# Attention's row gathers in blocks of eight, released by ScalarE's activation count

### What is the reference?

```python
h = (x_flat @ W_gat).reshape(M, HEADS, NUM_EXPERTS)
...
e = leaky_relu(a_src[src] + a_dst[dst], negative_slope=0.2)
e_max = segment_max(e, dst, num_segments=M)
ee = exp(e - e_max[dst])
denom = segment_sum(ee, dst, num_segments=M)
alpha = ee / (denom[dst] + 1e-16)
msg = h[src] * alpha[:, :, None]
agg = segment_sum(msg, dst, num_segments=M) ...
...
for ei in range(NUM_EXPERTS):
    g = where(topk_i == ei, w, 0.0).sum(-1)
    hh = gelu(x @ W1[ei] + b1[ei], approximate=False)
    out = out + g[..., None] * (hh @ W2[ei] + b2[ei])
```

### What was edited?

Blocks have eight gathers and there are two buffers, so a round has two blocks and as many rows as before. The lists for four rounds (eight blocks) come with one load, in two buffers taken in turn; the loop and its tail keep a list per block. Block number k (from 3 on) waits for `8 * (k - 2) // 3` finished activations; VectorE's counter `s_pace` is gone, in the loop too.

```diff
-MB = 4
-R3 = 4
+MB = 8
+R3 = 2
+HELD = 4
...
+    LEAD = 3
...
-        gi = sb("gi2", [P, R, MB], I32)
+        gi = sb("gi2", [P, 2, HELD * R, MB], I32)
+        gl = sb("gl2", [P, R, MB], I32)
...
                 for j in range(FIXED):
-                    pool.wait_ge(s_pace, j + 1)
-                    pool.sem_inc(s_go, 1)
+                    if j % HELD == 0:
+                        pool.wait_ge(s_lists[j // HELD % 2], 16 * (j // HELD // 2 + 1))
+                        pool.sem_inc(s_go, 1)
                     for r in range(R):
-                        pool.wait_ge(s_idx[r], 16 * j + 16)
-                        pool.sem_inc(s_go, 1)
+                        k = j * R + r
+                        if k >= LEAD:
+                            pool.wait_ge(s_ge, 8 * (k - LEAD + 1) // 3)
                         if j:
                             pool.wait_ge(s_put[r], 16 * j)
-                            pool.sem_inc(s_go, 1)
-                        rows_of(r)
+                        pool.sem_inc(s_go, 1)
+                        rows_of(r, gi[:, j // HELD % 2, j % HELD * R + r, :])
...
                 with pool.Fori(FIXED, last) as j:
-
-                    pool.wait_ge(s_pace, j + 1)
-                    pool.sem_inc(s_go, 1)
                     for r in range(R):
                         gather(j, r)
...
+                def lists_of(q):
+                    sp.dma_start(gi[:, q % 2, :, :], M["order"][q * HELD * ROUND:(q + 1) * HELD * ROUND, :].rearrange("(k p b) o -> p k (b o)", p=P, b=MB)).then_inc(s_lists[q % 2], 16)
...
+                for q in range(2):
+                    lists_of(q)
                 for r in range(R):
-                    list_of(0, r)
+                    sp.sem_inc(s_idx[r], 16 * FIXED)
+                    list_of(FIXED, r)
...
                 for j in range(FIXED):
                     for r in range(R):
                         store(j, r)
-                        list_of(j + 1, r)
+                    if (j + 1) % HELD == 0 and j + 1 + HELD < FIXED:
+                        lists_of((j + 1) // HELD + 1)
...
-                    dve.sem_inc(s_pace, 1)
```

More of the change, by code:

```diff
@@ L2112, in gat_edges_and_experts @@
     assert AT_OFF < UNITS - 2
+    assert FIXED % HELD == 0
+    LEAD = 3
     with ExitStack() as ctx:
@@ L2158, in gat_edges_and_experts @@
         s_ex = sem("s_ex4")
+        s_lists = [sem(f"s_lists{b}") for b in range(2)]
         s_idx = [sem(f"s_ei{r}") for r in range(R)]
@@ L2163, in gat_edges_and_experts @@
         s_go = sem("s_go4")
-        s_pace = sem("s_pace4")
-        AHEAD = 4
         s_w = [sem(f"s_w4{e}") for e in range(NE)]
@@ L2195, in _, with rows_of @@
                                         base=0, pattern=[[1, P]], channel_multiplier=-1).then_inc(s_const, 1)
-                def rows_of(r):
+                def rows_of(r, at):
                     for b in range(MB):
                         pool.indirect_dma_start(er[:, r, b, :], None, M["row_dram"],
-                                                bass.IndirectOffsetOnAxis(ap=gi[:, r, b:b + 1], axis=0)).then_inc(s_get[r], 16)
+                                                bass.IndirectOffsetOnAxis(ap=at[:, b:b + 1], axis=0)).then_inc(s_get[r], 16)
                 def gather(j, r):
@@ L2207, in gather @@
                     pool.sem_inc(s_go, 1)
-                    rows_of(r)
+                    rows_of(r, gl[:, r, :])
                 for j in range(FIXED):
-                    pool.wait_ge(s_pace, j + 1)
-                    pool.sem_inc(s_go, 1)
+                    if j % HELD == 0:
+                        pool.wait_ge(s_lists[j // HELD % 2], 16 * (j // HELD // 2 + 1))
+                        pool.sem_inc(s_go, 1)
                     for r in range(R):
-                        pool.wait_ge(s_idx[r], 16 * j + 16)
-                        pool.sem_inc(s_go, 1)
+                        k = j * R + r
+                        if k >= LEAD:
+                            pool.wait_ge(s_ge, 8 * (k - LEAD + 1) // 3)
                         if j:
                             pool.wait_ge(s_put[r], 16 * j)
-                            pool.sem_inc(s_go, 1)
-                        rows_of(r)
+                        pool.sem_inc(s_go, 1)
+                        rows_of(r, gi[:, j // HELD % 2, j % HELD * R + r, :])
                 pool.wait_ge(s_most, 1)
@@ L2235, in list_of @@
                 def list_of(j, r):
-                    sp.dma_start(gi[:, r, :], M["order"][bass.ds((j * R + r) * (P * MB), P * MB), :].rearrange("(p b) o -> p (b o)", p=P)).then_inc(s_idx[r], 16)
+                    sp.dma_start(gl[:, r, :], M["order"][bass.ds((j * R + r) * (P * MB), P * MB), :].rearrange("(p b) o -> p (b o)", p=P)).then_inc(s_idx[r], 16)
+                def lists_of(q):
+                    sp.dma_start(gi[:, q % 2, :, :], M["order"][q * HELD * ROUND:(q + 1) * HELD * ROUND, :].rearrange("(k p b) o -> p k (b o)", p=P, b=MB)).then_inc(s_lists[q % 2], 16)
                 def store(j, r):
@@ L2452, in give @@
                     nc.vector.tensor_tensor(eo[:, b, 0:T, :], ps_n[b][:, 0:T, :], b2[:, e, None, :].broadcast_to([P, T, D]), ALU.add).then_inc(s_e, 1)
-                    dve.sem_inc(s_pace, 1)
                 dve.sem_inc(s_e, 2)
-                dve.sem_inc(s_pace, AHEAD)
                 lists()
@@ L2470, in _ @@
                         own_and_last()
-                dve.sem_inc(s_pace, E2 // (R * P * MB))
                 first_sums()
```

### Where does the old version spend its time?

The page is one execution under the profiler, slowest core; times in us unless marked ns, Lnnn a source line. Parts: engine busy times, 40 slices in busy tenths (PEclk is TensorE's granted clock), DMA queues, the critical chain, the costliest instruction groups (busy, mean ns, idle before and its releaser), DMA issues. The chain is left out here.

```text
span 2472.1 us, 30710 instructions
## 1 busy us (share of the span) xinstructions
PE 2049.9 (83%) x10560; PEld 1391.8 (56%) x10560; DVE 1468.1 (59%) x2697; ACT 759.2 (31%) x1269; POOL 1522.3 (62%) x1510
## 2 busy tenths in 40 slices
PE   1499897999999999999989859999999999950037
PEld 1355675555556666655657636666666666640026
DVE  7587676656576666666547853454454444227974
ACT  2244443333433343433434421111111111210025
POOL 0477676567677676666625547777777777764401
PEclk9699998999999999999999959999999999985569
DMA  6965558444444454434433332222222222224627
GB/s 203 322 199 176 168 171 291 151 136 138 125 143 145 141 146 132 144 112 122 121 105 116 114 107 52 52 54 51 52 53 52 51 53 52 60 43 143 209 79 319
DMA packets 255569, 315.55 MB, mean 128 GB/s; under 512 B 83388, under 2 KB 210065, under 8 KB 254387
## 3 DMA queue, kind: packets, MB, share of 16 engines
q0 software_dynamic: 62784, 129.53, 20.0%
q1 hardware_dynamic: 148168, 143.58, 18.6%
q10 hardware_dynamic: 44458, 40.43, 5.0%
HBM read 237.88 MB, written 75.52 MB: 127 GB/s over the span
## 5 line engine op out<-in xcount | busy, mean ns | idle before, releaser
L780 POOL DMA_INDIRECT c_xg<-xb_dram,src x784 | 788.3, 1005 | 351.3 <-issue 231.9
L2199 POOL DMA_INDIRECT er<-row_dram,gi x608 | 575.8, 947 | 187.2 <-issue 180.0
L2288 PE MATMUL ps_em<-zT_all,ew 128*128 128x512 f32 (+1 forms) x832 | 352.4, 576 | 17.9 <-DMA eb_r<-in_eb 15.9
L2298 PE MATMUL ps_en<-ew,hid 128*128 128x256 f32 x1568 | 346.8, 379 | 0.0
L2298 PEld LDWEIGHTS ps_en<-ew,hid 128*128 128x128 f32 x1568 | 298.1, 190 | 59.8 <-issue 22.4
L2328 ACT ACTIVATE hid<-ps_em,eb 128x512 f32<-128x512 f32 (+1 forms) x208 | 137.4, 662 | 580.5 <-PE ps_em L2288 572.2
L2452 DVE TENSOR_TENSOR eo<-ps_en,eb_r 128x1024 f32<-128x1024 f32 (+1 forms) x52 | 60.5, 1163 | 411.7 <-PE ps_en L2298 411.7
L807 PE MATMUL ps_e<-c_we,c_eaT 64*128 64x256 f32 x1568 | 228.9, 412 | 38.7 <-DVE c_xg L1136 33.9
L2288 PEld LDWEIGHTS ps_em<-zT_all,ew 128*128 128x128 f32 x832 | 151.5, 192 | 181.7 <-issue 162.4
L1136 DVE TENSOR_TENSOR c_xg<-ps_e,c_xg 128x1024 f32<-128x1024 f32 x196 | 235.2, 1216 | 10.4 <-DMA c_xg<-xb_dram,src 5.3
L989 ACT ACTIVATE c_xg<-c_xg 128x1024 f32<-128x1024 f32 x196 | 205.0, 1053 | 111.5 <-DVE c_xg L1136 73.9
(11 more groups left out here) (311 smaller groups left out, 2638.3 us busy)
## 6 DMA issues: line engine op xcount, KB each, us to landing
c_eaT<-in_eaT SPq DMA_DIRECT2D x196, 128.0 KB
eo_dram<-eo ACTq DMA_DIRECT2D x48, 512.0 KB
eo<-eo_dram SPq DMA_DIRECT2D x8, 2048.0 KB, 11.8
c_xg<-xb_dram,src POOLq DMA_INDIRECT x784
c_xl<-xn_dram SPq DMA_DIRECT2D x24, 512.0 KB, 5.1
c_xm<-xm_dram SPq DMA_DIRECT2D x24, 512.0 KB, 4.3
erow<-c_none ACTq DMA_DIRECT2D x1, 10240.0 KB
er<-row_dram,gi POOLq DMA_INDIRECT x608
```

Source lines behind the costliest of these rows:

```text
L780: pool.indirect_dma_start(xg[:, k % NB, b, :], None, M["xb_dram"], bass.IndirectOffsetOnAxis(ap=M["src1"][:, k * B + b:k * B + b + 1], axi ...
L2199: pool.indirect_dma_start(er[:, r, b, :], None, M["row_dram"], bass.IndirectOffsetOnAxis(ap=gi[:, r, b:b + 1], axis=0)).then_inc(s_get[r], 16)
L2288: m = pe.matmul(ps_m[n % NM][:, 0:w], w1[:, e, k, c * P:(c + 1) * P], xT[:, k, at], start=(k == 0), stop=(k == KD - 1))
L2298: m = pe.matmul(ps_n[b][:, t, :], hid[:, b, c, t * P:(t + 1) * P], w2[:, e, c, :], start=(c == 0), stop=(c == KE - 1))
```

### What were the times without the change?

| | |
|---|---|
| median of 3 runs | 2474.15 us |
| the profiled execution | 2473.81 us, its span 2472.1 us |
| mean granted clock of TensorE, share of full speed | 0.926 |
| TensorE (PE) busy | 2049.9 us, 83% |
| VectorE (DVE) busy | 1468.1 us, 59% |
| ScalarE (ACT) busy | 759.2 us, 31% |
| GpSimd (POOL) busy | 1522.3 us, 62% |
| row gathers of this stage (L2199) | 608, 575.8 us busy, mean 947 ns, 187.2 us idle before them, 180.0 of it "issue" |
| of experts' matmuls (L2288, L2298) | 352.4 and 346.8 us busy |

### What did the forecast say?

GpSimd's back-to-back row gathers, not TensorE, were taken to set the end of the experts' stage. With nothing from the regrouping and 2 us net at the start, 2474.15 + 2 = 2476 us, range 2471 to 2482.

### Did it help?

New time over old: 1.0026, so close to no change.

The changed kernel takes 2478.63 us, median of 23 runs (2474.98 to 2485.31), the kernel before 2473.05 us beside it (24 runs, 2467.68 to 2477.34). The ratio is 1.0026, 95% interval 1.0019 to 1.0032: slower by about a quarter of a per cent. The profiled execution took 2478.74 us, its span 2477.0.

What follows compares the result with a forecast made beforehand.

Steps and rivals of the forecast that it cites:

- the case to which I had given 0.22: Whole kernel: slower than the kernel before by over 0.2%; chance 0.22, against 0.67 within 0.2% and 0.11 faster.
- What sets the end: Experts' stage: GpSimd's 608 back-to-back gathers, 766.7 us at 1.26 us each, set its end, not TensorE; number and form stay.
- The step that failed: GpSimd's queues in the experts' stage: fewer waits, list loads and stores are off the path, so nothing expected; gap 0.30 us.
- The pace: Wait for ScalarE's activations should not bind: block 10's 21st starts at 1538.20 us, GpSimd comes there at about 1558.
- Two buffers leave a gather ten microseconds to land and be stored: Experts' gathers: two buffers of eight leave ten microseconds to land and be stored; the last store follows its gather by 2 us.
- The start: Stage's start: 2048 small list packets ahead of the weights cost 1.4 to 6.7 us by bounds; taken as 2 us net.
- The wait for a store behind the weights: Block 2 at the stage's start waits for a store behind the weights, where before it waited until 1478.37 for a list.
- The strongest way to slower: Stage's start: small packets at the upper bound and block 2 waiting for all, 6 us, giving 2480 us; slower case 0.22.

### Why was the prediction right in its range and wrong in its likeliest case?

I forecast 2476 us with a range of 2471 to 2482, and 0.67 for no change beyond 0.2%. Measured were 2478.63 us, inside the range, and a ratio of 1.0026 (1.0019 to 1.0032): slower by slightly more than 0.2%, the case to which I had given 0.22.

**The main cause.** The end of the experts' stage follows GpSimd's 608th and last row gather; in the changed kernel the experts are done 34 us before it. With the change, five of these gathers, one in 112, have 1.93 to 2.00 us in front of them instead of 0.30, together 8.36 us more on the path that sets the end. They come with the number of semaphores on which the gathers' landings are counted: two buffers have two, where the four buffers of the kernel before had four. With two semaphores to each buffer and all else of the change kept, the pauses vanished and the kernel took 2473.79 us, 1.0005 of the kernel before (0.9995 to 1.0015). With four buffers of eight (each block held back until the store two blocks before it had landed, and GpSimd's all-reduce moved behind the gathers), the pauses were absent with four semaphores (2466.69 us, 0.9979 of the kernel before) and back at the same five gathers with two (2476.47 us, 1.0024).

**What sets the end: right.** I read from the trace that GpSimd's back-to-back gathers, not TensorE, close the stage, and that their number and their own duration stay. Both held: 608 gathers, 946 against 947 ns each.

**The step that failed: I expected nothing from the regrouping, and kept 0.30 us as the gap of every gather.** Fewer waits, list loads and stores were to take work only from queues off this path, and the gap inside a block and at its border was the same 0.30 us before. So the sum had no term for blocks and buffers, and what they did was the larger part of the loss: blocks of eight in two buffers, put alone into the kernel before with its old lists and its old pace, gave 2477.73 us (1.0023) and the five pauses.

**The pace: right.** The changed kernel holds a block until ScalarE has finished a certain number of activations. I held that this count comes about 20 us before GpSimd asks for it. Without this wait the kernel took 2479.27 us, with the same pauses; the count costs nothing.

**Two buffers leave a gather ten microseconds to land and be stored: right, and no reason for the pauses.** No gather of the changed kernel waited for a store for more than the usual gap. GpSimd's queue, which takes instructions ahead of the engine, is held closer to it than with four buffers of eight (7.2 us ahead at most waits instead of 15.2), but four buffers held as close (7.1) had no pauses.

**The start: right in direction, more than twice too large.** I priced the 2048 small packets of the longer index lists, ahead of the experts' weights, at 2 us net, with 1.4 to 6.7 us as bounds. The first gather came 1.51 us later, and the second use of the first buffer came without its old wait of 0.98 us, a gain of 0.68: 0.8 us net. The wait for a store behind the weights that I feared for block 2 (gather 16) did not come: 0.30 us stand before it. With one list to a block again, and else only the blocks and buffers changed, the first gather came 1.6 us sooner, which puts its delay on the long list.

**What gave time back.** Between the last gather and the next stage 5.85 us pass instead of 9.17. I had assumed no difference. GpSimd's closing DRAIN is the instruction that ends last there, and it ends 3.3 us sooner after the last gather. Why, the runs do not settle: in the four kernels with two buffers and the five pauses it ended 4.94 to 4.95 us after the start of the last gather, in the kernel before and with two semaphores to each buffer, both without pauses, 8.21. Four buffers of eight with no pauses, but with a stop of 40 us at the all-reduce, had a tail of 5.22 us. And with four buffers of eight and the all-reduce moved behind the gathers the kernel with pauses had the longer tail (12.06 against 11.03 us). In the changed kernel it hides part of the loss: 8.8 us at the last gather stand against 5.6 in the medians, and taking the pauses away with two semaphores to each buffer gave 7.6 us back at the last gather but only 4.3 at the start of the next stage.

So the range held by luck: a start of 0.8 us instead of 2, plus pauses of 8.4 us that I did not see, minus some 3 at the tail. The strongest way to slower that I named, 6 us from the list packets, was not the one that happened.

### What carries over to other kernels?

When blocks and buffers are regrouped, the semaphores change with them. If a chain of equal DMA instructions on one engine sets the end, look at the longest single wait and at the spacing of the odd ones, not at totals: five pauses of 2 us are 10 us in 190 and invisible on the page of the profile. When a ring of buffers is made shallower to save instructions that no one waits for, try it with as many landing semaphores as before; here that alone took the loss back (1.0005 of the kernel before instead of 1.0026). And look at the tail too: a delay at the last gather need not reach the end in full.

### What did the runs show of the hardware that I had not expected?

- In this stage, GpSimd's 608 indirect DMAs, all of one form, paused once in 112 for about 1.7 us over the usual gap of 0.30 when their landings were counted on two semaphores in turn, by blocks of eight, and did not when there were four. The period followed neither the number of instructions (156 to a period instead of 128), nor the pace, nor the number of buffers. Why it is 112, and what is done in the pause, stays open.
- The pause is not the block's own wait. In the changed kernel GpSimd's queue had passed that wait between 8.6 and 10.3 us before the gather behind the pause started. This gather started 2.85 to 3.01 us after the start of the one before it in every run with pauses. Afterwards the queue was less far ahead: in the changed kernel it reached the next wait 6.2 us, five gathers, before the engine did, instead of some 13.4 us, eleven gathers. That fits a queue that was held at the pause as well, but this is argued, and what held it no run shows.
- More semaphores are no sure cure. In the kernel's first stage with row gathers (784, in blocks of eight), before and after the change alike, gathers 113, 305, 401, 497 and 593 have gaps of 0.9 to 1.9 us as second gathers of their blocks, with six landing semaphores and three buffers. They are multiples of 96 apart, not of 112. Whether that is the same thing wasn't tried.
- Four buffers of eight with the all-reduce moved behind the gathers took 0.9985 (0.9976 to 0.9995) of the kernel before: with the all-reduce left ahead of the loop the same kernel took 2500.46 us, with 40.09 us between two gathers, so that stop hangs on where the all-reduce stands. How much of this gain the move alone would bring to the kernel before was not measured.
